# Three of nine stage DMA issues, and some first loads, moved from SyncE's queue to ScalarE's

**Profiler page.** How to read it: one execution, slowest core, us unless ns; L and a number is a source line. 1 busy time by engine, 2 the same in 40 slices (tenths; PEclk the granted TensorE clock), 3 DMA queues, 4 the chain that set the end, 5 groups by cost and what they waited for, 6 DMA issues and landing times.

```text
span 256.3 us, 4838 instructions; the slowest of 8 cores (249.8 to 256.3 us)
## 1 busy us (share of the span) xinstructions
PE 195.0 (76%) x1888; PEld 159.7 (62%) x1888; DVE 171.4 (67%) x485; ACT 74.6 (29%) x175; POOL 39.1 (15%) x52
## 2 busy tenths in 40 slices
PE   0658742689858899999967679999659897597890
PEld 0337531567747799999967334556537676496780
DVE  0768754545777877886878454575775566768984
ACT  2275350522434223332313211314213333232000
POOL 0178884220040001100010100000100001100002
PEclk9996875567999999999999775999965579869655
DMA  6625346488000000000001230000240000000001
GB/s 135 187 56 127 75 129 172 101 200 282 10 0 3 0 1 3 0 3 0 3 1 47 90 111 0 3 0 3 79 149 23 3 3 3 0 0 0 0 4 41
DMA packets 11303, 13.09 MB, mean 51 GB/s; under 512 B 1936, under 2 KB 10896, under 8 KB 11152
## 3 DMA queue, kind: packets, MB, share of 16 engines
q1 hardware_dynamic: 11280, 12.77, 18.2%
HBM read 7.79 MB, written 0.26 MB: 31 GB/s over the span
## 4 chain that ended last, share of the span: by engine, by line
PE 57%; DVE 22%; ACT 8%; DMA 4%; issue 4%; SPq 2%; POOL 1%; DVEq 0%; POOLq 0%
PE pair L611 9%; PE pair L528 6%; PE pair L386 6%; PE pair L532 5%; PE pair L390 5%; PE pair L387 5%; PE pair L495 4%; ACT work L688 3%; DVE xT L922 3%; PE pair L477 3%; PE pair L516 3%; DVE x L1030 3%; DVE row_max L911 3%; DVE work L1044 2%; DMA plain<-in_plain 2%
## 5 line engine op out<-in xcount | busy, mean ns | idle before, releaser
L386 PE MATMUL pair<-xT_hi,w_lo 128*128 128x256 f32 (+1 forms) x124 | 41.9, 338 | 4.5 <-DVE xT_lo L1017 3.0
L611 PE MATMUL pair<-plain,work 128*128 128x128 f32 (+2 forms) x264 | 40.9, 305 | 3.6 <-DVE x L1030 2.9
L911 DVE TENSOR_REDUCE row_max<-pair 128x8 f32<-128x1024 f32 x24 | 29.0, 1224 | 21.8 <-PE pair L495 21.8
L688 ACT ACTIVATE work<-pair 128x1024 f32<-128x1024 f32 x24 | 23.8, 1023 | 59.9 <-PE pair L516 59.8
L611 PEld LDWEIGHTS pair<-plain,work 128*128 128x128 f32 (+2 forms) x264 | 36.1, 214 | 5.2 <-issue 2.9
L390 PE MATMUL pair<-xT_lo,w_hi 128*128 128x256 f32 (+1 forms) x124 | 36.7, 296 | 0.0
L387 PE MATMUL pair<-xT_hi,w_hi 128*128 128x256 f32 (+1 forms) x124 | 36.6, 295 | 0.0
L706 ACT ACTIVATE work<-pair 128x256 f32<-128x256 f32 (+1 forms) x58 | 21.1, 382 | 51.6 <-PE pair L390 51.6
L742 POOL TENSOR_TENSOR rstd<-var,half 128x2 f32<-128x2 f32 x12 | 8.3, 690 | 158.6 <-DVE var L825 158.6
L386 PEld LDWEIGHTS pair<-xT_hi,w_lo 128*128 128x128 f32 (+1 forms) x124 | 24.6, 198 | 7.0 <-DVE xT_lo L1017 3.7
L1039 DVE SCALAR_TENSOR_TENSOR work<-work,pair 128x256 f32<-128x256 f32 (+1 forms) x58 | 23.1, 414 | 8.7 <-ACT work L706 8.2
(11 more groups left out here) (128 smaller groups left out, 247.6 us busy)
## 6 DMA issues: line engine op xcount, KB each, us to landing
ring<-in_split SPq DMA_DIRECT2D x16, 176.0 KB, 3.4
k_pairs<-parts SPq DMA_DIRECT2D x36, 64.0 KB, 2.0
q_stack<-parts SPq DMA_DIRECT2D x18, 128.0 KB, 2.1
plain<-in_plain SPq DMA_DIRECT2D x1, 2120.0 KB, 10.2
ring<-in_split SPq DMA_DIRECT2D x4, 160.0 KB, 2.9
plain<-in_plain SPq DMA_DIRECT2D x2, 192.0 KB, 6.0
ring<-in_split SPq DMA_DIRECT2D x3, 128.0 KB, 3.9
const<-in_const SPq DMA_DIRECT2D x1, 328.0 KB, 4.7
```

What stands on the lines that cost most here:

```text
L386: mm(out, wl, hi, start=True, stop=False)
L611: last = mm(g.DOWN[e % 2][:, b * C:(b + 1) * C], g.hidden[r0:r0 + rows, v % 2, b * N:(b + 1) * N], W(wname)[r0:r0 + rows, col:col + C], st ...
L688: act_fn(g.probs[:, b, u].rearrange("p r x n -> p (r x n)"), g.pair[1 - u][:].rearrange("p r c -> p (r c)"), ACT.Exp, scale=SCALE).then_in ...
L911: nc.vector.tensor_reduce(to, g.pair[u][:].rearrange("p r (x n) -> p r x n", n=N), AX, ALU.max).then_inc(s.max.sem, 1)
```

**Starting point.**

| what | value |
|---|---|
| profiled execution | 258.2 us (slowest core's span 256.3 us) |
| spans of the cores | 249.8 to 256.3 us, mean granted TensorE clock 0.821 to 0.860 of full speed |
| busy on the slowest core | PE 195.0 us (76%), DVE 171.4 us (67%), ACT 74.6 us (29%), POOL 39.1 us (15%) |
| chain that ended last | PE 57%, DVE 22%, ACT 8%, DMA 4%, issue 4%, SyncE's queue 2% |
| `k_pairs` issues | 36, 64.0 KB each, 2.0 us from issue to landing |
| `q_stack` issues | 18, 128.0 KB each, 2.1 us from issue to landing |
| 36 to 50 us | PE busy 5.66 of 14.00 us, granted clock 0.50 |
| 85 to 135 us | PE busy 46.77 of 50.00 us, granted clock 1.00 |
| ACT at the start | table load 0.74 to 2.03 us, then nothing until a copy at 8.09 us |

**Reference program.**

```
x = ln(x + linear_attention(x))            # L0, two l2-normed squares
x = ln(x + cross_attention(x, ctx))        # X0: 16 heads of 8, softmax, with biases
x = ln(x + 7 experts, top 1, + shared(x))  # F0: SwiGLU, inner width 352
x = ln(x + windowed_attention(x))          # A1: 16 heads of 8, window of 64
x = ln(x + cross_attention(x, ctx))        # X1
x = ln(x + 8 experts, top 2, + shared(x))  # F1: inner width 64, shared 128
```

**Patch.** The issues of the third high/low part of k (two DMAs) and of the second copy of q (one) of each softmax stage go to ScalarE, behind the activation that writes the part. ScalarE also issues, ahead of everything else, the first weights (`plain[:, 0:qkv]`), the second group's x and both groups' ctx. Every engine's fixed order is another one; the counts that the semaphores wait for stay the same.

```
 ORDERS = {
     "SP":
-        "22202221222122112020022222222121121000011110000",
+        "22220211222202222002211222222020002111100001111",
...
+        def key_rows(engine, g, s, part, i, src):
+            to = g.k_pairs[4 * i + part::8, :, i, :]
+            engine.dma_start(to.bitcast(f32), src[64 * i:64 * (i + 1)].bitcast(f32)).then_inc(s.k_in.sem, 16)
+
+        def query_rows(engine, g, s, part, src):
+            engine.dma_start(g.q_stack[part::4].bitcast(f32), src.bitcast(f32)).then_inc(s.q_in.sem, 16)
...
         @block.sync
...
-            sp.dma_start(plain[:, 0:qkv], plain_d[:, 0:qkv]).then_inc(ld_first, 16)
...
-            for g in groups[1:]:
-                sp.dma_start(g.x_in, rows(x_d, g.g)).then_inc(g.linear.ld_x.sem, 16)
-            for g in groups:
-                sp.dma_start(g.c_in, rows(ctx_d, g.g)).then_inc(g.linear.ld_c.sem, 16)
...
                 keys(0, g.k_hi)
-                keys(2, g.k_hi)
                 yield
                 sp.wait_ge(s.k_lo.sem, s.k_lo.at(1))
                 keys(1, g.k_lo)
                 yield
                 sp.wait_ge(s.q_hi.sem, s.q_hi.at(1))
-                sp.dma_start(g.q_stack[0::4].bitcast(f32), g.q_hi.bitcast(f32)).then_inc(s.q_in.sem, 16)
-                sp.dma_start(g.q_stack[1::4].bitcast(f32), g.q_hi.bitcast(f32)).then_inc(s.q_in.sem, 16)
+                query_rows(sp, g, s, 0, g.q_hi)
                 yield
                 sp.wait_ge(s.q_lo.sem, s.q_lo.at(1))
-                sp.dma_start(g.q_stack[2::4].bitcast(f32), g.q_lo.bitcast(f32)).then_inc(s.q_in.sem, 16)
+                query_rows(sp, g, s, 2, g.q_lo)
...
         @block.scalar
...
                 act_fn(g.k_hi, g.KEYS, ACT.Identity, bias=K("X0_bk") if s.biased else 0.0).then_inc(s.k_hi.sem, 1)
+                yield
+                sc.wait_ge(key_fills, SEQS * (g.g + 1))
+                sc.wait_ge(s.k_hi.sem, s.k_hi.at(1))
+                for i in range(NI):
+                    key_rows(sc, g, s, 2, i, g.k_hi)
...
                 act_fn(g.q_hi, g.QUERIES, ACT.Identity, bias=K("X0_bq") if s.biased else 0.0).then_inc(s.q_hi.sem, 1)
+                yield
+                sc.wait_ge(pad_fills, 2 * g.g + 2)
+                sc.wait_ge(s.q_hi.sem, s.q_hi.at(1))
+                query_rows(sc, g, s, 1, g.q_hi)
                 yield
...
+            qkv = PLAIN["A0_qkv"][1]
+            sc.dma_start(plain[:, 0:qkv], plain_d[:, 0:qkv]).then_inc(ld_first, 16)
+            for g in groups[1:]:
+                sc.dma_start(g.x_in, rows(x_d, g.g)).then_inc(g.linear.ld_x.sem, 16)
+            for g in groups:
+                sc.dma_start(g.c_in, rows(ctx_d, g.g)).then_inc(g.linear.ld_c.sem, 16)
             sc.wait_ge(fills, 1)
             act_fn(tables[:], half[:], ACT.Exp)
```

More of the change, by code:

```diff
@@ L78 @@
     "SP":
-        "22202221222122112020022222222121121000011110000",
+        "22220211222202222002211222222020002111100001111",
     "PE":
[L81 to L84, removed]
+        "0110010100101101100001110011000110010001101011001001110110100001001101010011011000111001101101010001"
+        "1101100001100010011100110001101101100101011010001101110010011010001110001001100000001001000111011011"
+        "1001111111001011001000110110100111001001011101011101010001100101101011001010110111000010000101010111"
+        "010001101011011110010111",
     "ACT":
-        "0102002022101102112122020112202112022122122001100121211011000100101011101021001001201101001100110101"
-        "10100101101000011001101011000110011001111010101000100",
+        "0102100220101201202112120021212202200121122002211002110001002120111011010100110010010211011001011001"
+        "00100011000101010111101011100001100011111001100110000011010110111",
     "POOL":
-        "022212222002112202122210222222212022210101010",
+        "012222222200122122022102122222201222201010101",
     "DVE":
[L91 to L94, removed]
+        "2220102012020110210100110101010010111000110100001111100000101011101001011000111100110011100010011101"
+        "1001010001100011000110101101101100001011011101001010100100001010000000100101101101111101101101010111"
+        "0010110011100101000001101111101010110100001111100001100101100010010001010101101011011010011011011010"
+        "101011101",
 }
@@ L306, in decoder_kernel, with rows @@
         assert PIECE_AT[-1] == SPLIT_COLS
+        def key_rows(engine, g, s, part, i, src):
[3 more added lines that the diff above has]
+            engine.dma_start(g.q_stack[part::4].bitcast(f32), src.bitcast(f32)).then_inc(s.q_in.sem, 16)
+        def rows(d, g):
+            return d[g * SEQS:(g + 1) * SEQS].rearrange("b n c -> n b c")
         @block.sync
         def _(sp):
-            def rows(d, g):
-                return d[g * SEQS:(g + 1) * SEQS].rearrange("b n c -> n b c")
             def load_piece(n):
@@ L335, in keys @@
                     for i in range(NI):
-                        sp.dma_start(g.k_pairs[4 * i + part::8, :, i, :].bitcast(f32), src[64 * i:64 * (i + 1)].bitcast(f32)).then_inc(s.k_in.sem, 16)
+                        key_rows(sp, g, s, part, i, src)
                 sp.wait_ge(pad_fills, 2 * g.g + 2)
@@ L654, in linear @@
                 yield
-                keys(g, following)
+                yield from keys(g, following)
                 yield
@@ L678, in softmax @@
                 if not s.cross:
-                    keys(g, s)
+                    yield from keys(g, s)
                     yield
```

**Forecast.** TensorE and VectorE were taken to set the time, with SyncE's queue 2% of the chain. Gains of 0.6 + 1.5 + 0.6 = 2.7 us, against 0.5 us for ScalarE's delay, led to 254.4 us, between 250.0 and 258.3.

**Effect.** The kernel now needs 2.2% more time.

The changed kernel takes 261.96 us (median of four runs, 261.69 to 264.87), the kernel before beside it 257.31 us (255.87 to 258.57). The ratio is 1.0218, with an interval of 1.0177 to 1.026: slower by 2.2% (by the two medians 1.8%).

What follows compares the result with a forecast made beforehand.

Steps and rivals of the forecast that it cites:

- The new order may fill the waits better or worse; I count nothing: Over the whole kernel: the effect of the changed fixed orders on the engines' waits, put at nothing either way.
- ScalarE's own delay: On ScalarE: 18 stage issues, some 10.4 us, delay exponentials or k copies of the other group; 0.5 us counted as loss.
- The gain of 1.5 us at X0 and 0.6 us at X1: Entries into X0 and X1: copies of q leave SyncE's queue, so the chain waits less; 1.5 us and 0.6 us saved.
- The gain of 0.6 us at the start: Kernel start: first weights issued 1.0 us earlier as ScalarE's first issue; 0.6 us counted, since transfers share DMA engines.
- in A1 there was nothing to gain: Stage A1: TensorE has no wait for copies of q there, so no gain was expected.
- the strongest slower way: Six stage entries: groups lose interleaving, ScalarE's issues precede the other group's copies; 1 us each, about 261 us.

**Why the prediction was wrong.**

The prediction was 254.4 us (its own terms give 254.5), with a range of 250.0 to 258.3; the kernel took 262.0 us beside 257.3 us before, 2.2% more by the ratio. Direction and range both missed.

**The main cause of the loss is TensorE's clock under the new orders, in A1 above all.** There the granted clock falls a second time on every core, to 0.50 (1.2 of 2.4 GHz), at 163 to 169 us, and comes back at 173 to 179 us; the leading group's A1 takes 50.7 us on the median core instead of 46.5. That is 4.2 of the 6.1 us by which the median core ends later. What the fall costs is shown by one execution of the changed kernel with its copies of k back on SyncE. Four of its eight cores had the second fall and took 50.3 to 51.1 us for A1, the other four, with the same program, 46.7 to 47.1 us; of the five cores that entered F0 at 73.0 to 73.9 us, the two with the fall ended at 256.9 and 257.1 us, the three without at 253.2 to 253.7 us. The other three cores entered F0 at 76.7 to 78.2 us, behind a fall of the clock in X0; the two of them that also fell in A1 ended last, at 260.6 and 261.8 us. The slowest core is the metric, and this kernel took 261.18 us (ratio 1.0209, 1.0091 to 1.0328). With the orders of before put back as its one difference it took 257.16 us (ratio to the kernel before 0.9998), and in its profile no core fell in A1 a second time; nor did any in the profiles of the kernel before and of the other kernels with the old orders in A1.

On the core that sets the time the account is less simple. In the two profiled executions the slowest core ends 3.5 us later than before: 3.0 us are lost up to F0, 0.3 in F0 and 4.4 in A1, and 4.2 are gained behind A1, where the slowest core of the kernel before is at the lower clock for some 27 us up to 230 us and that of the changed kernel for some 14. So A1 is the largest loss on either count, but the late entry into F0, the product of a slower first stage and a faster X0, weighs as well, and no run separates the two. Nor is the second fall the only way to 2%: with the new orders to the middle of F0 and the old ones behind it no core fell in A1, and the kernel still took 263.57 us (ratio 1.021), with F0 2.0 us longer than before and A1 at 47.4 to 49.7 us.

The orders bring the fall about as far as this, by what stands before it in the traces: around 162 to 167 us they set one sequence's row maxima and scores in a row, and TensorE waits for VectorE twice (0.62 and 0.78 us) because the next matmul of the order isn't ready. In the old order score and value matmuls that are ready stand there; on its slowest core TensorE was busy 3.97 and 3.88 of 4.00 us from 162 to 170 us, on that of the changed kernel 3.39 and 3.11. The Trainium skill says on its page "TensorE: Matmul & The Clock Gate" (section "What's actually happening") that the clock has two levels, 1.2 and 2.4 GHz, set by how busy the array has lately been; the traces agree, with eight score matmuls at 1.12 us on a core that fell and 0.66 us on one that had not.

Sparse work alone doesn't decide it. In the execution in which four cores fell, a core as sparsely busy as they were (2.50 of 4.00 us, beside 2.54 on one that fell) did not fall. What separates the cores in the traces is when the clock had risen before. In that execution, in the changed kernel's and in one with the new orders from the middle of F0 on and no issue moved, 14 of 24 cores fell; the clock had risen on them 3.8 to 8.2 us before the end of the first of the two waits, on nine of the ten others 2.6 to 3.0 us, on one 12.5 us. In the last of these kernels only two of eight cores fell, and it took 258.71 us (ratio 0.9993); in the changed one the clock had risen 3.8 or 7.6 us before on all eight, and all fell. That the moved issues act by shifting the waits against the rise of the clock would fit this; no run tests it.

**"The new order may fill the waits better or worse; I count nothing" is the step that failed.** The new orders were put at nothing without a reason. With the copies of k on SyncE and every issue alike, the kernel took 257.16 us with the old orders and 261.18 us with the new ones: about 4 us, the largest term, and it turned the sign.

**ScalarE's own delay was counted at 0.5 us and is larger.** With the issues moved and the old orders kept, the kernel took 1.0% more (ratio 1.0101, 1.0037 to 1.0165), 2.6 us. Within the intervals all of it comes from the copies of k: with those back on SyncE the ratio was 0.9998 (0.9951 to 1.0045), and with X0's alone back it stayed at 1.0133 (1.0069 to 1.0197). In that last kernel ScalarE issues two of them in a row, 1.48 us, between the part of k and the part of q; the part of q came 1.99 us behind that of k, without the issues 0.57 us, and A1 took 48.2 instead of 45.3 us on the median core. These 1.4 us are half of what A1 lost; the other half wasn't followed. The prediction spread the price of an issue over an engine that is 29% busy; here the issue stands on the chain. In the full change this price isn't seen as a separate sum: taking the copies of k off ScalarE under the new orders didn't make the kernel measurably faster (1.0209, 1.0091 to 1.0328, against 1.0218).

**The gain of 1.5 us at X0 and 0.6 us at X1 by shorter queues of issues didn't come.** With the old orders, and the copy of q and the first loads alone moved, the ratio was 0.9998 with a lower end of 0.9951, 1.3 us, where 2.7 us were forecast, and TensorE still waited 6.7 us for the copies of q (before 6.4). The chain from the first part of q to the second group's first score in X0 shows why. In the kernel before, its slowest core:

```profile
36.94 0.47 ACT parts L682
37.42 0.39 ACT w_hi L725
37.80 0.37 ACT parts L682
...
38.20 0.89 DVE parts L931 x2
...
43.35 2.89 DMA q_stack<-parts
```

With the copy of q on ScalarE, in the old orders:

```profile
37.56 0.48 ACT parts L687
...
38.12 0.60 ACTq L315
...
38.77 0.50 ACT w_hi L734
39.26 0.37 ACT parts L687
...
39.66 0.89 DVE parts L946 x2
...
44.20 3.30 DMA q_stack<-parts
```

SyncE's queue is one issue of 0.59 us shorter, but that issue now holds up ScalarE's second part of q, the other group's, and VectorE's low parts, which start behind it and which the last copies are waiting for, start 2.10 us behind the first part of q instead of 1.26. The last copy lands 9.94 us behind the start of that part (44.20 + 3.30 - 37.56), before 9.30 us (43.35 + 2.89 - 36.94). The issue was not taken off the chain; it was moved to an earlier place on it. In the full change the waits for q did fall, from 6.4 to 2.7 us, as the step expected, but X0 is entered 4.5 us later: in the new order of the first stage VectorE adds the first group's output at 32.81 us, behind 4.87 us of idling, where before it did so at 29.39 us. X0 itself is 3.2 us shorter, so the shorter waits were given back ahead of it. With the old orders put back in the first stage alone the kernel took 262.7 us (ratio 1.0147, 1.0071 to 1.0222); as X0 was still entered at 36.1 us and all eight cores fell in A1, this doesn't tell what the late entry costs.

**The gain of 0.6 us at the start was mis-sized.** The first weights are issued 1.0 us sooner, as forecast (0.75 instead of 1.74 us), and land 3.5 us behind their issue instead of 5.5. But TensorE's first wait fell only from 7.3 to 7.1 us, because `const` now lands last: issued at 1.24 us as before, it takes 5.8 us instead of 4.7.

**What held:** in A1 there was nothing to gain. The sentence on the strongest slower way came to 261 us, near the 262.0 measured, by lost interleaving and ScalarE's issues ahead of the other group's copies. Both are in the traces: the groups enter A1 11.7 to 13.1 us apart instead of 8.1, and ScalarE's issues cost 1.4 us at an entry into A1 in the old orders. But what made the loss large was the clock, which the sentence did not have, so its nearness in microseconds is luck.

**What to carry to other kernels.**

An issue moved from a queue engine to an engine that computes is free only where that engine's next instruction isn't on the chain; look at the instruction behind the issue, not at the engine's busy share (here 29%, and two issues cost 1.4 us at a stage's entry). A new fixed order is a change of its own and is worth testing by itself: here it decided between 257.16 and 261.18 us with every issue alike. Read the granted clock stage by stage and core by core in both traces, because the slowest core sets the time and one more fall of the clock on it, about 4 us here, undoes more than the saved waits give. The core that sets the time may be another one, with another loss, than before: compare the slowest cores by stages, and not the medians alone.

**What the runs showed of the hardware that had not been expected.**

Eight cores with one program in one execution can differ in whether TensorE's clock falls: four of eight in A1 in one kernel, two of eight in another, all eight in the changed one, and the fall costs about 4 us of a stage of 46 us. The two waits of TensorE ahead of it were of 0.62 and 0.78 us. Whether a core fell went with the time that its clock had been up when the waits came (3.8 to 8.2 us on the 14 that fell, 2.6 to 3.0 us on nine of the ten that did not, 12.5 us on the tenth).

An issue on ScalarE takes about what one on SyncE takes. On core 0 of the kernel with the old orders and the copies of k for A1 and X1 on ScalarE, a copy of q took 0.54 to 0.61 us to issue (SyncE 0.55 to 0.68), a copy of k 0.54 to 0.89 us (SyncE 0.53 to 0.88); on ScalarE three of the second ones of two in a row took 0.88 to 0.89. Why these are longer wasn't tried.
